# One ring of three PSUM bank pairs for the scores and the maxima of a routed attention

### What is the reference?

```python
q = (x @ wq).reshape(B, S, 8, 16).transpose(0, 2, 1, 3)
k = (x @ wk).reshape(B, S, n_kv, 16).transpose(0, 2, 1, 3)
v = (x @ wv).reshape(B, S, n_kv, 16).transpose(0, 2, 1, 3)
...
scores = jnp.einsum('bhqd,bhkd->bhqk', q, k) / jnp.sqrt(16)
attn = jax.nn.softmax(scores, axis=-1)
out = jnp.einsum('bhqk,bhkd->bhqd', attn, v).transpose(0, 2, 1, 3).reshape(B, S, 128)
return out @ wo
```

### Which lines change?

The three single banks and the four score banks become a ring of three bank pairs (banks 0 to 5), which score pairs and maximum pairs pass through in one order; the output sum moves to bank 6, and shifts, values' projection, sums, norms and output products pass one by one through bank 7. A maximum pair holds the even and the odd head of one tile, and one reduction of 114 x 2 x 342 reads both. A pair may be written once the pair three places earlier has been read, by VectorE (maxima) or by ScalarE (scores). Each slot's order on TensorE is score pair, maximum pair, score pair, maximum pair, values. The maxima of the next stage are spread over the first seven slots of a stage, its two shifts stand behind slot 7 and inside slot 8, and the first four maximum pairs of the stage after next fill slots 7 and 8. The copy of the values moves among the first maxima, and the choice of the output weights moves from the start to behind the shift of group 3, chunk 0.

```diff
-def ring_items():
-    def maxima(stage):
-        p, c = stage // NC, stage % NC
-        units = [(g * NT + t) * 2 + j for g in (2 * p, 2 * p + 1) for t in range(3 * c, 3 * c + 3) for j in range(2)]
-        return [("max", n, part) for n in units for part in range(NC)]
-    items = [(-1,) + item for item in maxima(0)]
-    for stage in range(STAGES2):
-        after = maxima(stage + 1) if stage + 1 < STAGES2 else []
-        slot = NT * stage - 1
-        items += [(slot,) + item for item in after[:AHEAD]]
-        items += [(slot, "shift", g, stage % NC) for g in (2 * (stage // NC), 2 * (stage // NC) + 1)]
-        later = after[AHEAD:]
-        items += [(NT * stage + k * NT // len(later),) + item for k, item in enumerate(later)]
-    items += [(min(NT * (n + 1) + 2, QUADS + 1), "sum", n, 0) for n in range(STAGES2)]
-    items += [(min(NT * (n + 1) + 3, QUADS + 1), "norm", n, 0) for n in range(STAGES2)]
-    items += [(min(NT * (NC + c + 1) + 4, QUADS + 1), "out", c, 0) for c in range(NC)]
-    return sorted(items, key=lambda item: item[0])
+def maxima(stage):
+    p, c = stage // NC, stage % NC
+    return [("max", g * NT + t, part) for g in (2 * p, 2 * p + 1) for t in range(3 * c, 3 * c + 3) for part in range(NC)]
+def shift(stage, n):
+    return [("shift", 2 * (stage // NC) + n, stage % NC)] if stage < STAGES2 else []
+def slot_items(m):
+    stages = [maxima(stage) for stage in range(STAGES2)] + [[], []]
+    items = []
+    if m < 0:
+        for k, item in enumerate(stages[0]):
+            items += [item] + ([("v", k // 6, 0)] if k % 6 == 5 else [])
+        ahead = stages[1][:AHEAD]
+        return items + ahead[:2] + shift(0, 0) + ahead[2:3] + shift(0, 1) + ahead[3:]
+    stage, r = m // NT, m % NT
+    if m < QUADS:
+        own = stages[stage + 1][AHEAD + 2 * r:AHEAD + 2 * r + 2] if r < 7 else stages[stage + 2][2 * r - 14:2 * r - 12]
+        items += [("score", 2 * m, 0)] + own[:1] + [("score", 2 * m + 1, 0)]
+        items += (shift(stage + 1, 1) if r == 8 else []) + own[1:]
+    if 1 <= m <= QUADS:
+        items += [("values", m - 1, 0)]
+    items += shift(stage + 1, 0) if r == 7 else []
+    items += [("sum", n, 0) for n in range(STAGES2) if m == min(NT * (n + 1) + 2, QUADS + 1)]
+    items += [("norm", n, 0) for n in range(STAGES2) if m == min(NT * (n + 1) + 3, QUADS + 1)]
+    return items + [("out", c, 0) for c in range(NC) if m == min(NT * (NC + c + 1) + 4, QUADS + 1)]
 AHEAD = 4
 STAGES2 = 2 * NC
 PASS1 = 4 * NT * 2
 QUADS = 2 * NC * NT
-RING = ring_items()
+PLAN = [item for m in range(-1, QUADS + 2) for item in slot_items(m)]
+PAIRED = [item for item in PLAN if item[0] in ("max", "score")]
+RING = [item for item in PLAN if item[0] not in ("max", "score", "values")]
 BUILDS = [(kind, g, c) for g in range(4) for kind in "qk" for c in range(NC)]
 BUILD_BANKS = 5
 def through_ring(*item):
-    return 1 + next(r for r in range(len(RING)) if RING[r][1:] == item)
-def items_at(slot):
-    return [r for r, item in enumerate(RING) if item[0] == slot]
+    return 1 + RING.index(item)
+def paired_before(k, kind):
+    return sum(item[0] == kind for item in PAIRED[:k])
+def pair_banks(*item):
+    return 2 * (PAIRED.index(item) % 3)
...
-                copy(o2T[:, g, CH * c:CH * (c + 1)], ps[:, 4 * BANK:4 * BANK + CH]).then_inc(o3_sb, 1)
+                copy(o2T[:, g, CH * c:CH * (c + 1)], ps[:, 6 * BANK:6 * BANK + CH]).then_inc(o3_sb, 1)
...
-                            nc.scalar.activation(p2[0:kk, n % 4, :, :], banks(2 * (n % 2), 2, kk, CH),
+                            nc.scalar.activation(p2[0:kk, n % 4, :, :], banks(pair_banks("score", n, 0), 2, kk, CH),
...
-                for r, item in enumerate(RING):
-                    ring_step(r, *item[1:])
-                    if item[1:] == ("shift", 0, 0):
-                        routed_values()
+                for item in PLAN:
+                    if item[0] == "max":
+                        pair_max(*item[1:])
+                    elif item in RING:
+                        ring_step(*item)
+                    if item == ("shift", 3, 0):
                         choose(wo_sel[:].rearrange("p g n -> p (g n)"),
                                [wo_all[:, i, :, :].rearrange("p g n -> p (g n)") for i in range(3)])
-            def routed_values():
-                dve.wait_ge(pads_zero, 1)
-                dve.wait_ge(v2_ps, NC)
-                for c in range(NC):
-                    last = nc.vector.tensor_copy(
-                        v2[:, 3 * c:3 * c + 3, :, 0:K1],
-                        ps[0:T, c * BANK:c * BANK + 3 * D].rearrange("p (t h c) -> p t h c", t=3, h=H1))
-                last.then_inc(v2_ready, 1)
...
-            def ring_step(r, kind, n, c):
+            def pair_max(u, part):
+                k = paired_before(PAIRED.index(("max", u, part)), "max")
+                width = min(CH, SEQ - CH * part)
+                dve.wait_ge(max_ps, k + 1)
+                nc.vector.tensor_reduce(third_max[:, 2 * u:2 * u + 2, part],
+                                        banks(pair_banks("max", u, part), 2, T, width), axis=AX, op=ALU.max,
+                                        negate=True).then_inc(max_read, 1)
+                g, t = u // NT, u % NT
+                if (g % 2, t % 3, part) == (1, 2, NC - 1):
+                    dve.wait_ge(max_read, k + 1)
+                    stage_max(g // 2 * NC + t // 3)
+            def ring_step(kind, n, c):
+                r = RING.index((kind, n, c))
                 dve.wait_ge(ring_ps, r + 1)
-                bank = ps[:, (5 + r % 3) * BANK:(6 + r % 3) * BANK]
-                if kind == "max":
-                    width = min(CH, SEQ - CH * c)
-                    last = nc.vector.tensor_reduce(third_max[:, n, c:c + 1], bank[0:T, 0:width], axis=AX, op=ALU.max,
-                                                   negate=True)
-                    last.then_inc(ring_read, 1)
-                    g, t, j = n // (2 * NT), n // 2 % NT, n % 2
-                    if (g % 2, t % 3, j, c) == (1, 2, 1, NC - 1):
-                        dve.wait_ge(ring_read, r + 1)
-                        stage_max(g // 2 * NC + t // 3)
+                bank = ps[:, 7 * BANK:8 * BANK]
+                if kind == "v":
+                    dve.wait_ge(pads_zero, 1)
+                    nc.vector.tensor_copy(v2[:, 3 * n:3 * n + 3, :, 0:K1],
+                                          bank[0:T, 0:3 * D].rearrange("p (t h c) -> p t h c", t=3, h=H1)
+                                          ).then_inc(ring_read, 1)
                 elif kind == "shift":
...
+            def pair_free(k):
+                if k >= 3 and PAIRED[k - 3][0] == "max":
+                    pe_.wait_ge(max_read, paired_before(k - 2, "max"))
+                elif k >= 3:
+                    pe_.wait_ge(p3_ready, paired_before(k - 2, "score"))
+            def pair_max(u, part):
+                pair_free(PAIRED.index(("max", u, part)))
+                g, t, first = u // NT, u % NT, pair_banks("max", u, part)
+                for j in range(2):
+                    at = (first + j) * BANK
+                    last = mm(ps[0:T, at:at + CH], q_head[j][:, g, T * t:T * (t + 1)], k4[0:T, g, CH * part:CH * (part + 1)])
+                last.then_inc(max_ps, 1)
+            def pair_scores(n):
+                gc, kt = n // 2 // NT, n // 2 % NT
+                g, c, first = 2 * (gc // NC) + n % 2, gc % NC, pair_banks("score", n, 0)
+                kk = LAST if kt == NT - 1 else T
+                pair_free(PAIRED.index(("score", n, 0)))
+                pe_.wait_ge(ring_read, through_ring("shift", g, c))
+                for j in range(2):
+                    at = (first + j) * BANK
+                    last = mm(ps[0:kk, at:at + CH], k4[0:T, g, T * kt:T * kt + kk], q_head[j][:, g, CH * c:CH * (c + 1)])
+                last.then_inc(s3_ps, 1)
+            def ring_item(kind, n, c):
+                r = RING.index((kind, n, c))
+                if r >= 1:
+                    pe_.wait_ge(ring_read, r)
+                bank = ps[:, 7 * BANK:8 * BANK]
+                if kind == "v":
+                    for i in range(3):
+                        t = 3 * n + i
+                        last = mm(bank[0:T, D * i:D * (i + 1)], xnT[:, T * t:T * (t + 1)], w_sel[:, 2 * D:3 * D])
                 elif kind == "shift":
...
-                for m in range(QUADS + 2):
-                    thirds = in_thirds(items_at(m), m < QUADS)
-                    if m < QUADS:
-                        gc, kt = m // NT, m % NT
-                        c = gc % NC
-                        pe_.wait_ge(ring_read, through_ring("shift", 2 * (gc // NC) + 1, c))
-                        kk = LAST if kt == NT - 1 else T
-                        for n in (2 * m, 2 * m + 1):
-                            if n >= 2:
-                                pe_.wait_ge(p3_ready, n - 1)
-                            for j in range(2):
-                                g = 2 * (gc // NC) + n % 2
```

(31 more changed lines are left out.)

### What does the profiler show before the change?

One profiled execution on the slowest core, in us unless ns is written; L12 is line 12 of the kernel. 1 busy time (PEld: TensorE's weight loads), 2 busy tenths in 40 slices (PEclk: granted clock), 3 DMA queues, 4 the chain that ended last, 5 costly groups with the idle time before them and its releaser, 6 DMA issues. The chain is left out here.

```text
span 1121.8 us, 17218 instructions; the slowest of 8 cores (1117.0 to 1121.8 us)
## 1 busy us (share of the span) xinstructions
PE 949.5 (85%) x5316; PEld 705.1 (63%) x5316; DVE 826.2 (74%) x3498; ACT 699.0 (62%) x1106; POOL 202.8 (18%) x296
## 2 busy tenths in 40 slices
PE   2689999999989999998989889884666377999986
PEld 1568887878767777776767667652445234555554
DVE  0455555667996889978998998768996578777751
ACT  0278888789978888888878876832223140554453
POOL 0000000002323224223333332332561000000000
PEclk9889999999999999999999998996778577888888
DMA  4332111111121121111111111000000100000000
GB/s 103 87 87 65 39 26 26 26 43 34 37 66 45 45 63 27 26 26 26 27 26 26 27 25 26 1 1 1 1 1 10 19 1 0 1 1 1 1 7 13
DMA packets 40697, 31.23 MB, mean 28 GB/s; under 512 B 16579, under 2 KB 40222, under 8 KB 40606
## 3 DMA queue, kind: packets, MB, share of 16 engines
q1 hardware_dynamic: 39302, 29.02, 11.5%
q10 hardware_dynamic: 1304, 1.11, 0.4%
HBM read 4.36 MB, written 0.52 MB: 4 GB/s over the span
## 5 line engine op out<-in xcount | busy, mean ns | idle before, releaser
L1635 PE MATMUL ps<-pt_whole,v_all 114*128 114x342 f32 x864 | 277.0, 457 | 0.0
L1635 PEld LDWEIGHTS ps<-pt_whole,v_all 114*128 114x128 f32 x864 | 160.8, 193 | 66.7 <-issue 3.3
L1292 DVE CUSTOM_DVE_ANT_0 rings<-rings 114x1025 f32<-114x1025 f32 x144 | 183.0, 1271 | 5.0
L782 ACT ACTIVATE rings<-ps 114x1026 f32<-114x1026 f32 (+1 forms) x146 | 149.8, 1026 | 54.8 <-PE ps L1635 29.0
L782 ACT ACTIVATE pt_whole<-ps 114x1026 f32<-114x1026 f32 x144 | 148.1, 1028 | 49.9 <-PE ps L1883 47.3
L922 ACT ACTIVATE rings<-rings,rowmax 114x1025 f32<-114x1025 f32 x144 | 166.1, 1154 | 18.1 <-DVE rowmax L1292 17.9
L1883 PEld LDWEIGHTS ps<-ident,rings 114*114 114x114 f32 x1296 | 137.2, 135 | 37.2 <-issue 21.7
L1883 PE MATMUL ps<-ident,rings 114*114 114x114 f32 x1296 | 150.2, 261 | 0.0
L1021 ACT ACTIVATE big<-ps 114x684 f32<-114x684 f32 (+1 forms) x108 | 75.5, 739 | 101.4 <-PE ps L1635 100.1
L1289 DVE TENSOR_SCALAR rings<-rings 114x1025 f32<-114x1025 f32 x144 | 102.4, 711 | 43.8 <-ACT rings L782 29.2
L1573 DVE TENSOR_REDUCE stage<-ps 114x1 f32<-114x342 f32 (+1 forms) x216 | 99.0, 507 | 34.3 <-PE ps L1635 34.1
(11 more groups left out here) (272 smaller groups left out, 1517.4 us busy)
## 6 DMA issues: line engine op xcount, KB each, us to landing
q_high<-pair_high SPq DMA_DIRECT2D x96, 85.5 KB, 2.1
q_rest<-pair_rest SPq DMA_DIRECT2D x96, 85.5 KB, 2.2
k_all<-pair_high SPq DMA_DIRECT2D x48, 85.5 KB, 2.1
k_all<-pair_rest SPq DMA_DIRECT2D x48, 85.5 KB, 2.2
base<-in_position_table SPq DMA_DIRECT2D x1, 513.0 KB
w_vo<-in_L_attn_Wv ACTq DMA_DIRECT2D x1, 512.0 KB
w_o<-in_L_attn_Wo ACTq DMA_DIRECT2D x1, 512.0 KB
routes<-in_L_ffn_W_q SPq DMA_DIRECT2D x2, 256.0 KB
```

Source lines behind the costliest of these rows:

```text
L782: return nc.scalar.activation(dst, src, ACT.Copy)
L1292: nc.vector.tensor_tensor_reduce(out=mring[:, s % 3, 0:SEQ], in0=ring[:, s % 2, 0:SEQ], in1=mring[:, s % 3, 0:SEQ], scale=-1.0 / math.sqrt ...
L1635: return nc.tensor.matmul(out_, lhsT, rhs, start=start, stop=stop)
```

### How fast was the old version?

| | before |
|---|---|
| median of the runs | 1123.96 us |
| profiled execution, its own time | 1123.63 us |
| its span, slowest core | 1121.8 us |
| TensorE matmul busy | 949.5 us (85%) |
| VectorE busy | 826.2 us (74%) |
| ScalarE busy | 699.0 us (62%) |
| maximum reductions (L1573), 216 | 99.0 us, mean 507 ns |
| exponentials of the routed attention (L1021) on the page | 75.5 us, mean 739 ns |

### What was expected?

TensorE was taken to bound the slots, VectorE the transitions, with a low clock behind them. Savings of 18, 1.5, 3.5 and 3 us, together 26, gave 1098 us, 1088 to 1110 in 8 of 10 cases.

### What happened to the run time?

Change in run time: -1.2%.

The changed kernel takes 1110.24 us (median of 4 runs, 1108.75 to 1112.01) against 1123.88 us (the three runs above with a fourth): a ratio of 0.9878, 95% interval 0.9859 to 0.9897, so 1.2% or 13.6 us less. In some executions of a kernel the cores of one die run at a lower granted clock and take some per cent longer; these are left out of all times and ratios here. The profiled execution has a span of 1110.1 us on its slowest core (1121.8 us before).

What follows compares the result with a forecast made beforehand.

Steps and rivals of the forecast that it cites:

- the start: Before the first stage: fewer reductions and the output weights' choice moved out were to save 3 us.
- stage 0: First stage, whose low clock at the start stays: to save 1.5 us.
- stages 1 to 4: Middle stages: each to go from about 27 us to 22.5, saving 18 us together.
- the last stage: Final stage, which began at clock 0.50 before the change: to save 3.5 us.
- maxima and shifts early, off the transition: Between two stages: shifts leave VectorE's path and run under slots 7 and 8; the transition cost nearly 5 us, with the sums.
- The wait: Inside a slot: second maximum pair needs the first score pair's exponential; values start about 1.2 us behind that exponential's start.
- A slot: Inside a stage: to grow from 2.0 to 2.1 us to about 2.4, with TensorE busy some 85% of it.
- the way to the other side: Gaps in every slot keep TensorE at the lower clock: 45 slots take 166 us against 133, ending near 1150; slower 0.05.

### Why was the prediction wrong?

The forecast was 1098 us, 26 us less, by four terms (the start 3, stage 0 1.5, stages 1 to 4 18, the last stage 3.5). The measured 1110.24 us, 13.6 less, is of the forecast sign and half its size, just outside the range that ended at 1110. Stages are counted from 0, each with nine slots, and a transition is the place between two stages.

**The main cause of the gain: maxima and shifts early, off the transition.** That part held. Before, VectorE's last nine maximum reductions with the maximum's split (4.6 us) and four shift additions (2.1 us) stood between two stages, and TensorE ran at a granted clock of 0.54 for 6.7 us behind one such place (1.00 is the level of 2.4 GHz, 0.50 that of 1.2). After, four of the five transitions are followed by 1.00. The Trainium skill ("TensorE: Matmul & The Clock Gate", Part 1) says that the gate gives either half or all of the pulses and nothing between; the trace agrees, with 0.50 and 1.00 in stretches that lie wholly in one level, and values like 0.54 or 0.61 where a window holds both. With the new order of maxima and shifts alone, in the old banks, the kernel took 0.9755 of the time before, about 27 us less, slots of 2.15 us and stages of 22.5 instead of 27.2; with only the shifts put back behind the last slot in the changed kernel, it took 0.9980. So the new order makes the kernel faster, and the rest of the change gives back about half. The shifts' own place is worth 11.5 us in the changed kernel. No run splits the 27 us of the old banks between shifts, maxima and the wait for one group's shift instead of both.

**The step that failed: stages 1 to 4 would go from 27 to 22.5 us and save 18.** They saved 3.8. The wait was foreseen (in a ring of three pairs, a slot's second maximum pair needs the banks of its first score pair, and so the end of its exponential), but it and the rest of the stage were mis-sized, and one cost was left out:

- A slot was put at 2.4 us and is 2.61. In the timeline the exponential starts 0.60 us into the slot and takes 0.75, the second maximum pair starts at 1.40, the values 0.50 later, the next slot 0.71 after them. The forecast had the values 1.2 us behind the exponential's start; it is 1.30, and the wait comes on top of undisturbed slots of 2.15 rather than 2.05: the kernel before had slots of 2.0 us with three maximum products and of 2.15 with four, and the changed one has four in every slot. Nine slots: 1.9 us a stage.
- What stands in the single bank (sums, norms) and the transition were put at 0.9 us together (22.5 less nine slots of 2.4). In stage 1 of the changed kernel the gaps between the first exponentials of neighbouring slots are 2.94, 2.61, 3.21, 2.87, 2.61, 2.62, 2.61, 2.86 and 2.85: above 2.61 that is 0.86 us for the sum and the norm in the third and fourth, and 0.8 in the first and the last two, around the shifts, 1.7 in all. So 0.8 us a stage more than forecast.
- The choice of the output weights, three VectorE operations of 1.4 us, was booked as a gain at the start. It had moved into a transition, held TensorE for 1.95 us there, and the clock fell to 0.55 for the next 7 us: stage 3 took 29.0 us against 25.2. Moved into a slot where VectorE has time, the kernel took 1105.56 us, about 4 us less. This was visible in the diff and not in the sum.

Together 7.6 + 3.2 + 3.8 = 14.6 us, against the 14.2 that were missing.

**The other steps.** The start was to give 3 us: the first exponential came 3.7 us earlier (5.0 when counted from the first maximum reduction; 1.4 of it is the weights' choice, and 2.0 the paired reduction, as the kernel with two reductions for each pair shows). Stage 0 was to give 1.5 and took 1.1 more, for the same longer slots. The last stage was to give 3.5 and gave 5.3, at a clock of 1.00 from its beginning. That start and last stage came out 2.5 us better than forecast and stage 0 2.6 worse is luck: they cancel, and the whole miss is that of stages 1 to 4. That the gaps of 0.2 us in each slot might keep TensorE at the lower clock, the way to the other side, did not happen: 12.02 us busy in 13.10 is granted 1.00. (Its 166 us for 45 slots against 133 would have made 1157 us; the 1150 given fits only with the gains of the start and the last stage taken off.)

**What the ring of pairs costs.** Maxima and shifts early in the old banks: 0.9755. The changed kernel with the weights' choice out of the transition: 0.9842. The difference, 0.0087 or about 10 us, belongs to the ring of pairs, its one bank for everything else, and the order at the start. The stages say where it goes: with the ring of pairs, stages 0 to 4 take 16 us more in all (127.3 against 111.4), the start 5.8 less (1.4 of it the weights' choice, which the old banks' kernel has there), the last stage 1.4 less. In a steady stage nine slots of 2.61 instead of 2.15 us are 4.1 us more, while what a stage takes beyond its nine slots is 1.7 us with the ring of pairs and 3.1 in the old banks. So the wait for the exponential in every slot is what costs, and the single bank shows no loss against the old ring; this split is read from the timelines, not from a run.

That the exponential's end is what starts the second maximum pair is shown by the kernel with that exponential in two passes: its end came about 0.05 us later, and the slot was 0.06 us longer, with ScalarE idle for 1.24 us of it. VectorE does not set the slot: with two reductions for each pair it stayed at 2.61 us, and the time at 0.9879 against 0.9878. In that kernel the start took 2.0 us more, and stages 0 and 3, which hold stretches at the lower clock, gave 1.2 us each back.

### What carries over to other kernels?

A ring shared by two kinds of tiles makes each wait for the other's reader. Count, for each place in the order, the work between a buffer's write and its next one against write, read and release together: here the first three pairs of a slot gave 1.03 us (0.41, 0.31 and 0.31) where 1.40 were needed, in every slot, with all three engines partly idle. The 0.37 us that are missing, and 0.09 because the first product behind a wait is followed after 0.25 us instead of 0.16, are the 0.46 us by which the slot grew. When a serial piece is taken off a transition, look for what else the same edit puts there: 1.4 us of unrelated work cost 4 us. And take a change of several parts apart before keeping it; here the new order alone, in the old banks, was worth twice the whole. A whole that does not move can also hide two effects: the single reduction for two heads won 2 us at the start, and they were lost again in stages with a stretch at the lower clock.

### What was not expected of the hardware?

- The same stop costs the clock on one core and not on another. With the shifts put back behind the last slot of the changed kernel, a transition of 4.58 us with 2.85 us of TensorE work was followed by a clock of 1.00 on the slowest core, and the last one by 0.57 and 0.50 for 12 us. In the same execution one transition, with the same instructions and the same waits of 1.13 and 0.60 us, was followed by 0.56 for 6.7 us on core 0 (its stage took 29.1 us) and by 1.00 on core 2 (26.6 us). So the program's order alone does not decide it, and no run here tells what does. A reading of the clock from one core is one draw of several.
- Successive instructions on one engine overlap: two exponentials of one bank, 0.46 us each, end 0.80 us after the first began, against 0.75 for one over both banks, and two reductions of 507 ns take 0.93 us, against 868 ns for one. Fusing two such passes saves 0.05 to 0.06 us, not the 0.15 to 0.17 us that the sum of single durations suggests.
